# Adjacency reloads issued from ScalarE's queue, and a new order of the exchanges and the residual work in the last turn of a pair

**Profile.** One profiled execution on the slowest core, in us unless ns is written; L12 is line 12 of the kernel. 1 busy time (PEld: TensorE's weight loads), 2 busy tenths in 40 slices (PEclk: granted clock), 3 DMA queues, 4 the chain that ended last, 5 costly groups with the idle time before them and its releaser, 6 DMA issues.

```text
span 1155.7 us, 14018 instructions
## 1 busy us (share of the span) xinstructions
PE 1135.4 (98%) x5145; PEld 943.9 (82%) x5145; DVE 775.6 (67%) x1025; ACT 505.6 (44%) x809; POOL 71.9 (6%) x101
## 2 busy tenths in 40 slices
PE   9999999999999999999999999999999999999995
PEld 8988888888878888888878888888887888888884
DVE  6984755657777566575787665754877757557576
ACT  6654444444434444444434444444444444444432
POOL 1000000000303000000033000000020300000003
PEclk9999999999999999999999999999999999999997
DMA  9543524416656243263654632623456646234142
GB/s 294 200 119 117 182 67 117 115 68 190 237 156 204 94 140 109 73 183 99 192 169 142 238 109 73 182 84 99 132 175 197 219 114 182 77 106 123 63 143 74
DMA packets 95116, 163.44 MB, mean 141 GB/s; under 512 B 9542, under 2 KB 27472, under 8 KB 95056
## 3 DMA queue, kind: packets, MB, share of 16 engines
q1 hardware_dynamic: 92992, 155.23, 43.7%
q0 software_dynamic: 2064, 7.35, 1.7%
HBM read 117.45 MB, written 12.58 MB: 113 GB/s over the span
## 4 chain that ended last, share of the span: by engine, by line
PE 88%; DVE 4%; DMA 3%; POOL 2%; issue 1%; ACT 1%; SPq 0%; ACTq 0%; DVEq 0%; POOLq 0%
PE slot L485 45%; PE slot L495 32%; PE slot L651 9%; DMA out_dram<-x_res 3%; PE slot L519 2%; POOL x_res L462 2%; DMA h_nodes<-in_adj_dram 1%; DVE node_tiles L942 1%; DVE x_res L963 1%; POOL rstd L453 1%; DVE agg L942 0%; PE slot L535 0%; DVE rbuf L948 0%; DVE stats L1061 0%; ACT agg L703 0%
## 5 line engine op out<-in xcount | busy, mean ns | idle before, releaser
L495 PE MATMUL slot<-adj_ops,node_tiles 128*128 128x512 f32 x1380 | 320.6, 389 | 1.5 <-issue 1.1
L495 PEld LDWEIGHTS slot<-adj_ops,node_tiles 128*128 128x128 f32 x1380 | 258.8, 188 | 56.3 <-issue 1.9
L942 DVE TENSOR_TENSOR agg<-rbuf,agg 128x512 fp32r<-128x512 f32 x92 | 59.4, 687 | 131.1 <-ACT agg L703 131.0
L495 PE MATMUL slot<-adj_sums,node_tiles 128*128 128x512 f32 x552 | 128.8, 389 | 0.0
L485 PE MATMUL slot<-agg,w4T_hi 128*128 128x512 f32 x384 | 126.3, 390 | 2.4 <-DVE agg L942 2.4
L485 PE MATMUL slot<-agg,w5T_hi 128*128 128x512 f32 x384 | 126.0, 389 | 0.0
L485 PE MATMUL slot<-node_tiles,u3T_hi 128*128 128x512 f32 x384 | 126.0, 389 | 0.0
L485 PE MATMUL slot<-agg,dzT_hi 128*128 128x512 f32 x384 | 126.0, 389 | 0.0
L495 PEld LDWEIGHTS slot<-adj_sums,node_tiles 128*128 128x128 f32 x552 | 103.6, 188 | 21.5
L651 PE MATMUL slot<-agg,u5T_hi 128*128 128x512 f32 x368 | 117.0, 389 | 0.0
L1201 DVE TENSOR_TENSOR rbuf<-rbuf,hT 128x1024 f32<-128x1024 f32 x48 | 58.7, 1224 | 75.0 <-ACT rbuf L773 74.8
(11 more groups left out here) (117 smaller groups left out, 1605.9 us busy)
## 6 DMA issues: line engine op xcount, KB each, us to landing
adj_ops<-saved_A SPq DMA_DIRECT2D x45, 2048.0 KB, 9.8
h_nodes<-rbuf SPq DMA_DIRECT2D x368, 64.0 KB, 5.4
x_in<-in_x_dram SPq DMA_DIRECT2D x7, 1024.0 KB, 10.8
hT<-x_res SPq DMA_DIRECT2D x112, 64.0 KB, 2.0
x_res<-in_x_dram SPq DMA_DIRECT2D x7, 1024.0 KB, 5.8
out_dram<-x_res POOLq DMA_DIRECT2D x7, 1024.0 KB, 10.2
saved_A<-adj_ops SPq DMA_DIRECT2D x2, 2048.0 KB, 14.7
weight_rows<-in_L_gnn_w_w_dram SPq DMA_DIRECT2D x3, 512.0 KB, 12.2
```

What stands on the lines that cost most here:

```text
L495: last = nc.tensor.matmul(ps, node[:, low, cols], mov[:, k, :], start=not adds and k == n == 0, stop=k == KC - 1 and n == 2, skip_group_ch ...
L942: return nc.vector.tensor_tensor(dst, src, hi.bitcast(F32), ALU.subtract)
```

**Old kernel.**

- median of 3 executions: 1157.63 us (1156.63 to 1157.71)
- the profiled execution, its own time: 1157.53 us
- its span: 1155.7 us, 14018 instructions
- TensorE (PE) busy: 1135.4 us, 98%, 5145 matmuls
- VectorE (DVE) busy: 775.6 us, 67%
- ScalarE (ACT) busy: 505.6 us, 44%
- GpSimd (POOL) busy: 71.9 us, 6%
- granted TensorE clock, mean: 0.995
- the chain that ended last: PE 88%, DVE 4%, DMA 3%, POOL 2%
- adjacency reload, 2048 KB, x45: 9.8 us median from issue to landing
- exchange `h_nodes<-rbuf`, 64 KB, x368: 5.4 us median to landing
- exchange `hT<-x_res`, 64 KB, x112: 2.0 us median to landing
- one low part, DVE L942, 128x512: 687 ns mean

**Computes.**

```python
h = x
for _ in range(3):
    a_in = a_out = einsum('nm,bmd->bnd', adj, h)
    av = concatenate([a_in, a_out], axis=-1)
    z  = sigmoid(av @ w3.T + b3 + h @ u3.T + bu3)
    r  = sigmoid(av @ w4.T + b4 + h @ u3.T + bu3)
    hv = tanh(av @ w5.T + b5 + (r * h) @ u5.T + bu5)
    h  = (1 - z) * h + z * hv
out = layernorm(x + h, axis=-1)
```

**Patch.** Both reloads of the adjacency home are issued by ScalarE: A22 when P1 is done, before ScalarE copies P1 out, and A11 when P4 is done, after ScalarE's last high part of the aggregate. The transposed blocks of the pair's next second x are written in turn 4 instead of turn 5. In turn 5 SyncE issues the first half of the final exchange (8 transfers), then the 16 transfers of the next x, then the second half (8). VectorE's residual in turn 5 moves ahead of the first `r * h`, and its statistics and variances move ahead of the low parts of `r * h`. Turn 0 keeps its place for the blocks and the residual work, and the last turn of all, which prepares nothing, keeps its own order.

```diff
@@ -350,9 +350,9 @@
             def load_x_res(n):
                 sp.dma_start(x_res[:], nat(x, n)).then_inc(s_xres, DMA)
 
-            def exchange_to_nodes(done, n, moved):
-
-                for c in range(CHUNKS):
+            def exchange_to_nodes(done, n, moved, chunks=range(CHUNKS)):
+
+                for c in chunks:
                     sp.wait_ge(done, nth(n, c))
                     for r in (2 * c, 2 * c + 1):
                         for i in range(Q):
@@ -389,11 +389,6 @@
                 i = pos % 2
                 final, fresh, prepare = kind(pos, first, last)
                 n = 2 * p - 1 if pos == 0 else 2 * p
-                if not first:
-
-                    sp.wait_ge(s_A22, DMA)
-                    sp.wait_ge(s_P[1], g)
-                    sp.dma_start(whole_home(STREAM), saved[1]).then_inc(s_A22, DMA)
                 if last and pos == 1:
 
                     sp.wait_ge(s_op_lo["B22"], g)
@@ -404,18 +399,18 @@
                     sp.wait_ge(s_res_free, n + 1)
                     load_x_res(n)
                 if final:
-                    exchange_to_nodes(s_fblocks, n, s_fin)
+                    exchange_to_nodes(s_fblocks, n, s_fin, range(1) if pos == POS - 1 and prepare else range(CHUNKS))
                 if fresh and prepare:
+                    if pos == POS - 1:
+                        sp.wait_ge(s_fblocks, nth(n, 1))
                     exchange_to_features(1 - i, x_res[:].rearrange("p (i k) d -> p i (k d)", i=Q), g + 1)
                 elif not fresh:
                     exchange_to_nodes(s_blocks, g + 1, s_prep)
+                if pos == POS - 1 and prepare:
+                    exchange_to_nodes(s_fblocks, n, s_fin, range(1, CHUNKS))
                 if final and prepare:
                     sp.wait_ge(s_prep, EXCHANGE * (g + 2))
                     load_x_res(n)
-                if prepare and not first:
-
-                    sp.wait_ge(s_P[4], g)
-                    sp.dma_start(whole_home(STREAM), saved[0]).then_inc(s_A11, DMA)
                 if pos == 1 and not last:
                     sp.wait_ge(s_op_lo["B22"], g)
                     load_x_in(2 * p + 2)
@@ -860,7 +855,9 @@
 
                 def half():
 
+                    act.wait_ge(s_A22, DMA)
                     act.wait_ge(s_P[1], g)
+                    act.dma_start(whole_home(STREAM), saved[1]).then_inc(s_A22, DMA)
                     act.wait_ge(s_op_lo["T1"], g)
                     act.wait_ge(s_T["T2"], g)
                     copy(held_1, X).then_inc(s_held1, 1)
@@ -892,6 +889,8 @@
                     C_hi(0, 1, Y)
                     act.wait_ge(s_P[4], g)
                     C_hi(1, 0, X)
+                    if prepare:
+                        act.dma_start(whole_home(STREAM), saved[0]).then_inc(s_A11, DMA)
 
                 if first:
                     first_half()
@@ -1156,7 +1155,7 @@
                     dve.wait_ge(s_P[7], g)
                     dve.wait_ge(s_held5, g)
                     add(held_5, X, held_5).then_inc(s_C22, 1)
-                    if fresh and prepare:
+                    if pos == 0 or (pos == POS - 2 and not last):
                         blocks_of_next_x()
                     dve.wait_ge(s_P[3], g)
                     dve.wait_ge(s_held2, g)
@@ -1229,17 +1228,23 @@
                 if prepare:
                     sums_of_nodes()
                     early_lo()
+                    if pos == POS - 1:
+                        residual(n)
                     rh(0)
                     late_node_lo()
                     rh(1)
-                    if final:
+                    if pos == POS - 1:
+                        dve.wait_ge(s_res, nth(n, 1))
+                        statistics(x_res, range(KT))
+                        variances(n, range(KT), KT * n)
+                    if pos == 0:
                         residual(n)
                     rh_lo(0)
-                    if final:
+                    if pos == 0:
                         dve.wait_ge(s_res, nth(n, 1))
                         statistics(x_res, range(KT))
                     rh_lo(1)
-                    if final:
+                    if pos == 0:
                         variances(n, range(KT), KT * n)
                     update(g, i, 0)
                 else:
```

**Estimate beforehand.** The prediction took TensorE, busy 98% of the span, to bound the kernel. From 1157.6 us it took off 3.5 us of closed waits and added 6.4 us of stalls in three turns 5, giving 1160.5 us, range 1154.5 to 1165.5.

**After the run.** The kernel now needs 2.2% more time.

The changed kernel took 1183.19 us (median of four, 1179.47 to 1186.85) against 1157.32 us of the kernel before on the same chip: a ratio of 1.0224, with a 95% interval of 1.0212 to 1.0237. The kernel became 2.2% slower, 26 us. The profiled execution of the changed kernel had a span of 1182.0 us and that of the kernel before 1155.7 us.

A forecast was written before the change was run, and what follows sets the result against it.

The forecast's parts named there:

- TensorE bounds the kernel, and the gaps to be closed are small: Whole span: TensorE busy 98% at granted clock 0.995; closable waits only 2.4 us (low part of aggregate) and 1.1 us.
- I take back all 3.5 us: Turns 0 and ahead of first block products: earlier statistics and A11 issue remove waits of 2.4 and 1.1 us.
- Everything stands behind the residual: 11.3 us of chain, a stall of 2.1 us in each of three turns 5: Turn 5: residual near 287, chain ends near 298.5, TensorE wants it at 296.4; three stalls cost 6.4 us.
- The sigmoid of r waits for the whole exchange, landing at 283 to 287; that stall would overlap with the other: Turn 5: r wanted near 285.5; its stall overlaps the residual chain's and gets no term of its own.
- the 6.4 us of the sum: Three turns 5: total loss forecast from the stalls of about 2.1 us behind the residual chain.
- A further risk is that the A22 reload lands after P4 wants it: A22 beside the exchanges, not ahead in one queue, may miss P4's need some 13 us later; no size given.
- On a queue free of the reload the exchange lands 2 to 3 us sooner, 1154.1 us: Turn 5: exchange and x_res load land sooner than assumed, no stall is left; faster by over 0.2% had 0.22.
- the other side: Strongest case against the forecast: no stall left in turn 5, 1154.1 us; faster by over 0.2% had chance 0.22.

**Why the prediction was wrong.**

The prediction had 1160.5 us, with 1154.5 to 1165.5 as its range; 1183.2 us were measured. It had the direction, and neither the size nor the main cause.

**The main cause is the move of the two 2 MB adjacency reloads from SyncE's queue to ScalarE's.** With the reloads alone moved the kernel took 1180.7 us; with the new order of turn 5 alone it took 1159.2 us; the kernel before took 1157.5 us beside both. Queue order had been a schedule: on SyncE's queue A22, which TensorE needs in the same turn, stood ahead of the exchange, and A11, needed in the next turn, stood behind the exchanges and the load of x_res. The move gave up both.

A22 was issued at the same place as before, and only its queue differed. In the first turn 4 it landed in 10.9 us ahead of the exchange on one queue, and in 14.1 us beside it from two; with the exchange cut to a quarter of its bytes all its waits together fell from 7.4 to 0.8 us. A11 was issued 8.4 us sooner in the first turn 5, just ahead of the second eight of the transfers that r waits for. Of the same 8 transfers of a final exchange, issued at the same pace, the median landed in 2.0 us with no reload in flight and in 6.9 us beside A11. That lateness is not one of two queues as such: transfers issued directly behind a reload on its own queue also took 6.9 us by the median. No run issued A11 this early from SyncE's queue, so for the wait for r it is not shown what the second queue adds to the sooner issue that it allowed. In the old order of turn 5 the sooner A11 met the 16 transfers of the next x instead (median 6.4 us instead of 2.0), and the load of x_res behind them was issued at 288.21 instead of 283.60; r was in time there, and the low parts of r*h and of the next aggregate were late.

The Trainium skill has a rule on this (DMA: Bandwidth & Descriptors, section "Issuing engines are not separate DMA queues"): transfers started by the scalar, sync or gpsimd engine run on the same 16 DMA engines and interleave, and issuing from several engines saves issue time alone. This case's traces agree: A22 and the exchange delayed each other from two queues, and the 0.56 to 0.61 us that SyncE no longer spent on issuing a reload made no turn shorter.

Step by step:

- *"TensorE bounds the kernel, and the gaps to be closed are small": right.* The three waits of 2.4 us in all for the low part of the aggregate went away in the changed kernel.
- *"I take back all 3.5 us": wrong.* The 2.4 us for the low part of the aggregate came back, with the new order alone too. The other 1.1 us were put down to a late A11 reload, and that was a misreading: in the kernel before the reload had landed at 343.7 and the product began at 349.92; at the other place it was 623.2 against 629.12. In the changed kernel there were 2.2 us of waits ahead of those products. And the three turns 0 became 6.2 us longer, not shorter. Most of their waiting was for A22, 1.10, 2.73 and 1.27 us, as it landed only after 14.6, 16.2 and 14.8 us there. Two more for the low part of r*h, 1.3 us together, come from the residual: A11 was asked for 20.6 us into the turn (at 328.25) instead of 31.1 us (at 332.96), and so beside the exchange of the next x. The load of x_res waits for that exchange, and was issued 6.7 us after its last transfer was issued, where the kernel before needed 1.6 us. The kernel before first, then the changed kernel:

```profile
320.39 10.58 SPq L368 DMA_DIRECT2D hT<-x_res  x16
332.54 0.38 SPq L351 DMA_DIRECT2D x_res<-in_x_dram  x1
```

```profile
323.67 10.47 SPq L368 DMA_DIRECT2D hT<-x_res  x16
340.84 0.38 SPq L351 DMA_DIRECT2D x_res<-in_x_dram  x1
```

- *"Everything stands behind the residual: 11.3 us of chain, a stall of 2.1 us in each of three turns 5": right in mechanism, twice too large.* With the order alone, the residual began at 285.67, as x_res landed in 5.6 us, where the prediction had it near 287, and the waits for the low part of r*h were 0.75, 1.02 and 1.30 us, 3.1 us in all instead of 6.4. (287 and the chain of 11.3 make 298.3 and a stall of 1.9 us, a little less than the prediction's 298.5 and 2.1.) The net price of the order was 1.6 us, less than the 3.1, as the 2.4 us at the turns 0 came back.
- *"The sigmoid of r waits for the whole exchange, landing at 283 to 287; that stall would overlap with the other": this step failed most.* It was put at no cost of its own. The prediction took the order of turn 5 and the reload's new place one at a time. Together, the second half was issued at 276.7 to 281.9 on one queue, and the 2 MB reload at 275.6 on the other. Each of the eight landed 6.2 to 7.1 us after its issue, the last at 288.5, where 287 had been the latest. ScalarE could compute r only then, TensorE waited 3.35, 3.02 and 2.93 us, and behind each wait its granted clock was down: it averaged 0.66 over 4.2 us, 0.51 over 6.1 us and 0.59 over 4.2 us. The stalls did overlap, but the wait for r was the longer one and hid the other: no wait for the low part of r*h is left in these turns. The three turns grew by 15.9 us, 9.3 of waits and 6.6 behind them, against the 6.4 us of the sum.
- *"A further risk is that the A22 reload lands after P4 wants it": a true mechanism with no term in the sum.* It came in seven waits, 7.4 us, 5.1 us in the turns 0, 1.5 in turns 4 and 0.9 in a turn 1. With only A22 moved it was 12.8 us of waits, up to 3.9 us long, and the kernel at 1177.1 us. The trace of the kernel before had the bound: TensorE wants the data for the last block product 16.3 us into the turn, the reload is issued at 2.8 us, and in a turn 4 reload and exchange together, 3.14 MB, filled a stretch of 14 us at a mean of 226 GB/s. Where the two share, the reload can land as late as both together, near 16.8 us; as the first in one queue it was in at 13.7.
- *"On a queue free of the reload the exchange lands 2 to 3 us sooner, 1154.1 us": the other side did not come.* The exchange to nodes had landed in 5.4 us by the median, and in the changed kernel took 6.2 us; the load of x_res went from 5.8 to 8.9 us in the first turn 5.

The parts do not add. With the new order, moving A22 alone costs 18 us, A11 alone 19 us, both 24; in the old order both cost 23. A wait in one place moves the transfers of the next: with A22 alone moved the 1 MB store was issued about 1 us ahead of A22 in all three turns 0, with both moved in one of them. So a single wait in the profile is not the price of its cause: with A11 alone put back the wait for r vanished, 9.3 us with its clock loss behind it, and the kernel won 6 us, as the waits for A22 grew by 5.4 us (in an execution 4 us slower than the median of its kernel).

What stays open: why a small transfer beside a reload takes 6 to 7 us instead of 2.0. With 16 KB instead of 64 KB transfers the wait for r was still 2.4 us a turn. Whether A11, issued as early from SyncE's queue, would have made r as late. And why the A22 reload lands later in turns 4 (13.8 to 14.1 us) than in turns 2 and 3 (11.4 to 12.4 us) of the changed kernel; the kernel before shows the same pattern, smaller (10.9 to 11.6 against 9.3 to 10.4 us).

**What to carry to other kernels.**

Before a big transfer goes to a queue of its own, list what was behind it in the old queue and what will now run beside it: the program order of a shared queue also decides which transfers start late enough to be out of the way, and that is lost. Then take each transfer's latest need, and its landing time beside the others (here 6.9 us for 2.0, and 11.4 to 17.4 us for about 10), not its landing time alone. Where two parts of a change meet in one stretch of time, work them out together.

**What the runs showed of the hardware that was not expected.**

- A 64 KB transfer landed in 2.0 us with no reload in flight, in 6.2 to 7.1 us beside a 2 MB reload of another queue, and in 6.2 to 7.9 us directly behind one on its own queue. In both cases the first of them were in before the reload was. Of eight 16 KB transfers beside a reload, the last took up to 6.2 us, as far as the start of r shows it.
- In the plain turns without an exchange beside it, the A11 reload landed in 8.4 to 9.8 us on either queue: the queue of ScalarE is not slower by itself.
- After a wait of TensorE of 3.35 us the granted clock averaged 0.66 over 4.2 us, so in part it was at 1.2 GHz, and 13 matmuls filled that time where the kernel before did 18 or 19 at 0.227 us each. After a wait of 2.73 us, for an A22 reload in a turn 0, it stayed at 1.00. With A11 alone moved, a wait of 1.80 us that came 4.8 us after one of 0.80 was followed by 0.64 over 4.4 us. So the length of the last wait alone does not tell.
